# One layer of adj @ (adj.T @ e) on one core: W applied to clipped, unscaled rows, and t copied to the quadrants shift by shift

## The diff under test

`relu` now reads the centred rows, before they are scaled by 1/std; TensorE turns and multiplies these unscaled rows. VectorE scales the clipped rows by 1/std itself and scales the product with W by 1/std times the diagonal. The four W transfers are issued behind two x loads, ahead of the third x load and the first adjacency group. The copies of t to the quadrants are cut into 32 copies of 32x128 instead of 8 of 32x512 and 4 of 32x256; the 8 that fill `t_own` come first, then one shift after another, and `sum_main` waits before each shift for the copies of that shift alone, and takes shift 0 from `t_own` (two buffers now). The orders on ScalarE, VectorE and TensorE in the first stage change with it: `keep_up` runs 22 matmuls in all instead of 33, and three groups of panel 1 instead of four go ahead of the first `sum_main`.

```diff
@@ -191,6 +192,10 @@
         def ego_rows(u):
             return EGO[:, u * BANK:(u + 1) * BANK]
 
+        def clipped_rows(u):
+            k = 6 + u % 2
+            return EGO[:, k * BANK:(k + 1) * BANK]
+
         diag_rows = rest_kept[0:GROUPS, 7 * BANK:8 * BANK]
 
         FREE = sets[:, set_slot(LAST - 2, 1), :]
@@ -203,6 +208,13 @@
         def reps(p):
 
             return last_rep if p == LAST else t_rep
+
+        def own(p):
+            return t_own[:, p % 2, :, :]
+
+        def t_of(p, n, q):
+
+            return reps(p)[:, q * SUB:(q + 1) * SUB, :] if n else own(p)
 
         def ego_work(k):
             return rest_kept[:, k * BANK:(k + 1) * BANK]
@@ -262,12 +274,12 @@
 
             load_x(0)
             load_x(1)
-            load_x(2)
-            natural(0, 0)
             sp.wait_ge(w_zeroed, 1)
             for s, Wm in enumerate((W_u, W_i)):
                 for half in range(2):
                     sp.dma_start(w_blk[half * D:(half + 1) * D, s, half * D:(half + 1) * D], Wm[:, :]).then_inc(w_in, 16)
+            load_x(2)
+            natural(0, 0)
             natural(0, 1)
             load_x(3)
             natural(0, 2)
@@ -400,8 +412,12 @@
                 nc.scalar.activation(ego_work(4 + u % 2), h_ps[u][:, :], ACT.Copy).then_inc(egoT_ready, 1)
 
             def relu(u):
-                act.wait_ge(normed, u + 1)
-                nc.scalar.activation(ego_rows(u), ego_work(u % 2), ACT.Relu).then_inc(ego_ready, 1)
+
+                act.wait_ge(centred, u + 1)
+                if u >= 2:
+                    act.wait_ge(ego_turned, u - 1)
+                    act.wait_ge(ego_ready, u - 1)
+                nc.scalar.activation(clipped_rows(u), ego_work(u % 2), ACT.Relu).then_inc(clipped, 1)
 
             def take_diag():
                 act.wait_ge(diag_turned, 1)
...
@@ -440,38 +456,40 @@
                     act.wait_ge(rest_summed, LAST)
                 elif p:
                     act.wait_ge(main_done, MAIN_TILES * p)
-                for a in range(NQ):
-                    for dh in range(DH):
-                        last = nc.scalar.activation(reps(p)[a * Q:(a + 1) * Q, :, dh * Q:(dh + 1) * Q],
-                                                    tT_sb[dh * Q:(dh + 1) * Q, :].rearrange("c (k d) -> c k d", d=Q), ACT.Copy)
-                last.then_inc(reps_ready, 1)
-                act.wait_ge(reps_ready, p + 1)
-                for a in range(NQ):
-                    part = slice(a * Q, (a + 1) * Q)
-                    last = nc.scalar.activation(t_own[part, :, :], reps(p)[part, a * SUB:(a + 1) * SUB, :], ACT.Copy)
-                last.then_inc(own_ready, 1)
-
+                    act.wait_ge(rest_summed, p)
+                for n, s in enumerate(SHIFTS):
+                    for a in range(NQ):
+                        q = shifted(a, s)
+                        for dh in range(DH):
+                            src = tT_sb[dh * Q:(dh + 1) * Q, q * SEG:(q + 1) * SEG].rearrange("c (k d) -> c k d", d=Q)
+                            dst = t_of(p, n, q)[a * Q:(a + 1) * Q, :, dh * Q:(dh + 1) * Q]
+                            last = nc.scalar.activation(dst, src, ACT.Copy)
+                    if n:
+                        last.then_inc(reps_ready, 1)
+                    else:
+                        last.then_inc(own_ready, 1)
+
+            relu(0)
             squares(0)
+            relu(1)
+            egoT_copy(0)
             root(0)
             squares(1)
-            relu(0)
-            egoT_copy(0)
+            take_diag()
+            egoT_copy(1)
+            relu(2)
...
@@ -552,8 +570,13 @@
             def norm(n):
                 dve.wait_ge(rooted, n + 1)
                 link(nc.vector.reciprocal(stats[:, n, 4, :], stats[:, n, 3, :]))
-                c = rows64(ego_work(n % 2))
-                nc.vector.tensor_tensor(c, c, per_row(stats[:, n, 4, :]), ALU.mult).then_inc(normed, 1)
+                if n == 0:
+                    dve.wait_ge(diag_ready, 1)
+                nc.vector.tensor_tensor(stats[:, n, 0, :], stats[:, n, 4, :], diag_sb[:, n * UB:(n + 1) * UB],
+                                        ALU.mult).then_inc(row_scale, 1)
+                dve.wait_ge(clipped, n + 1)
+                nc.vector.tensor_tensor(rows64(ego_rows(n)), rows64(clipped_rows(n)), per_row(stats[:, n, 4, :]),
+                                        ALU.mult).then_inc(ego_ready, 1)
 
             def scale_diag():
                 dve.wait_ge(diag_in, 16 * 4)
@@ -566,9 +589,9 @@
                 scaled = rows64(ego_work(6))
                 if u:
                     dve.wait_ge(e_ready, u)
-                else:
-                    dve.wait_ge(diag_ready, 1)
-                link(nc.vector.tensor_tensor(scaled, y, per_row(diag_sb[:, u * UB:(u + 1) * UB]), ALU.mult))
+                dve.wait_ge(row_scale, u + 1)
+                link(nc.vector.tensor_tensor(scaled, y, per_row(stats[:, u, 0, :]), ALU.mult))
+                dve.wait_ge(ego_ready, u + 1)
                 nc.vector.tensor_tensor(unit(e_sb, u), rows64(ego_rows(u)), scaled, ALU.add).then_inc(e_ready, 1)
 
             def turn(p, g):
...
@@ -670,10 +693,10 @@
         @block.tensor
         def _(pe):
             def turn_ego(u):
-                pe.wait_ge(ego_ready, u + 1)
+                pe.wait_ge(clipped, u + 1)
                 for j in range(RB):
                     last = nc.tensor.transpose(h_ps[u][:, j * P:(j + 1) * P],
-                                               ego_rows(u)[:, j * P:(j + 1) * P], ident[:, :])
+                                               clipped_rows(u)[:, j * P:(j + 1) * P], ident[:, :])
                 last.then_inc(ego_turned, 1)
 
             def turn_diag():
...
@@ -734,8 +757,11 @@
 
             def sum_main(p):
                 pe.wait_ge(turned, 2 * SET_GROUPS * (p + 1))
-                pe.wait_ge(reps_ready, p + 1)
                 for n, s in enumerate(SHIFTS):
+                    if n:
+                        pe.wait_ge(reps_ready, (NQ - 1) * p + n)
+                    else:
+                        pe.wait_ge(own_ready, p + 1)
                     for b in range(SUB):
                         for a in range(NQ):
                             q = shifted(a, s)
@@ -743,7 +769,7 @@
                             column = q * SEG + b * Q
                             for j in range(2):
                                 last = nc.tensor.matmul(h_ps[a][j * D:(j + 1) * D, :],
-                                                        reps(p)[part, q * SUB + b, :],
+                                                        t_of(p, n, q)[part, b, :],
                                                         set_rows(p, j)[part, :, column:column + Q],
                                                         start=(p == 0 and n == 0 and b == 0), stop=True,
                                                         skip_group_check=True)
@@ -756,25 +782,24 @@
                 for _ in range(count):
                     nc.tensor.matmul(spare_ps[:, 0:P], ident[:, :], ident[:, :], start=True, stop=True)
 
-            keep_up(22)
+            keep_up(10)
             turn_ego(0)
+            keep_up(2)
             pe.wait_ge(w_in, 16 * 4)
+            times_W(0)
+            turn_ego(1)
+            turn_diag()
             keep_up(4)
-            times_W(0)
-            turn_diag()
-            keep_up(2)
-            turn_ego(1)
-            keep_up(3)
             times_W(1)
-            keep_up(2)
+            turn_ego(2)
+            keep_up(6)
             sum_t(0, 0)
-            turn_ego(2)
+            times_W(2)
             sum_t(0, 1)
-            times_W(2)
+            turn_ego(3)
             sum_t(0, 2)
-            turn_ego(3)
+            times_W(3)
             sum_t(0, 3)
-            times_W(3)
 
             pe.wait_ge(diag_ready, 1)
             turn_ego(4)
@@ -784,11 +809,11 @@
             for g in range(2 * (PAIRS - 2), GROUPS):
                 sum_t(0, g)
 
-            for g in range(4):
+            for g in range(3):
                 sum_t(1, g)
             sum_main(0)
             sum_rest(0)
-            for g in range(4, GROUPS):
+            for g in range(3, GROUPS):
                 sum_t(1, g)
             for p in range(1, LAST):
                 for g in t_order(p + 1):
```

More of the change, by code:

```diff
@@ L74, in gnn_layer_kernel @@
         t_rep = sb("t_rep", [P, NQ * SUB, D])
-        t_own = sb("t_own", [P, SUB, D])
+        t_own = sb("t_own", [P, 2, SUB, D])
         ident = sb("ident", [P, P])
@@ L108, in gnn_layer_kernel @@
         rooted = sem("rooted")
-        normed = sem("normed")
+        clipped = sem("clipped")
+        row_scale = sem("row_scale")
         root_warmed = sem("root_warmed")
@@ L431, in take_odd @@
                 if p:
-                    act.wait_ge(reps_ready, p)
+                    act.wait_ge(reps_ready, (NQ - 1) * p)
                 nc.scalar.activation(tT_sb[:, :], tT_ps[p % 2][D:2 * D, :], ACT.Copy).then_inc(odd_taken, 1)
```

(57 more changed lines are left out.)

## The program it belongs to

```python
h = jnp.maximum(_layernorm(x, axis=-1), 0.0)             # x: 5120 x 64, adj: 5120 x 5120
u = par_u[0] * par_u[1] * (diag_u[:, None] * h[:2048] @ W_u) + h[:2048]
i = par_i[0] * par_i[1] * (diag_i[:, None] * h[2048:] @ W_i) + h[2048:]
e = jnp.concatenate([u, i], axis=0)
t = adj.T @ e
g = adj @ t
out = (g - mean(g)) * rsqrt(var(g) + 1e-5) * ln_gamma + ln_beta + h
return x + out
```

## Baseline

| | |
|---|---|
| time, median of 3 | 386.07 us |
| the profiled execution's own time | 387.03 us |
| its span in the trace | 385.2 us |
| TensorE busy | 372.3 us (97%) |
| VectorE, ScalarE, GpSimd busy | 266.6, 175.6, 102.4 us |
| TensorE waits for adjacency loads, total | 3.2 us in 4 waits |
| bytes moved | 108.16 MB, 281 GB/s over the span |
| DMA rate from 0 to 2 us, 2 to 3 us, 10 to 20 us, 20 to 31 us | 4, 235, 381, 387 GB/s |
| granted TensorE clock from 0 to 370 us | 1.00 |

### Its profile

How to read it: one execution, slowest core, us unless ns; L and a number is a source line. 1 busy time by engine, 2 the same in 40 slices (tenths; PEclk the granted TensorE clock), 3 DMA queues, 4 the chain that set the end, 5 groups by cost and what they waited for, 6 DMA issues and landing times.

```text
span 385.2 us, 8280 instructions
## 1 busy us (share of the span) xinstructions
PE 372.3 (97%) x3730; PEld 143.9 (37%) x3730; DVE 266.6 (69%) x183; ACT 175.6 (46%) x248; POOL 102.4 (27%) x105
## 2 busy tenths in 40 slices
PE   7999799999999999999999999999999999999992
PEld 7743133333333343333334333332333343334451
DVE  5999858999678837854992787478358927860445
ACT  3532940870843366064508514460644176039232
POOL 1002930732800260053008003400620070044004
PEclk9999999999999999999999999999999999999997
DMA  7999999999389929975993999399669929700004
GB/s 260 380 387 386 386 386 386 387 380 387 139 288 389 386 77 388 388 272 187 382 387 141 339 387 365 110 381 386 220 223 388 386 103 372 277 2 3 3 2 136
DMA packets 56283, 108.16 MB, mean 281 GB/s; under 512 B 2478, under 2 KB 5038, under 8 KB 56248
## 3 DMA queue, kind: packets, MB, share of 16 engines
q1 hardware_dynamic: 55776, 107.42, 76.5%
q10 hardware_dynamic: 472, 0.22, 0.2%
HBM read 106.32 MB, written 1.31 MB: 279 GB/s over the span
## 4 chain that ended last, share of the span: by engine, by line
PE 82%; SPq 8%; DMA 7%; DVE 1%; issue 1%; ACT 0%
PE two_ps L745 36%; PE two_ps L704 35%; PE two_ps L715 9%; DMA sets<-in_adj_dram 7%; SPq L261 7%; PE two_ps L729 1%; SPq L257 1%; SPq L270 1%; DVE x_sb L667 0%; DVE sets L650 0%; DVE sets L638 0%; ACT sets L501 0%; DVE stats L647 0%; DVE stats L643 0%
## 5 line engine op out<-in xcount | busy, mean ns | idle before, releaser
L577 DVE STREAM_TRANSPOSE sets<-sets 128x2048 f32<-128x2048 f32 x80 | 177.8, 2278 | 28.1 <-PE two_ps L704 28.1
L704 PE MATMUL two_ps<-sets,e_sb 128*64 128x512 f32 x656 | 146.9, 595 | 3.2 <-DMA sets<-in_adj_dram 3.2
L348 POOL COPY rest_kept<-rest 32x1024 f32<-32x1024 f32 x72 | 74.6, 1036 | 210.9 <-PE two_ps L715 207.2
L745 PE MATMUL two_ps<-sets,t_rep 32*64 32x512 f32 x2304 | 125.9, 589 | 0.0
L584 DVE STREAM_TRANSPOSE rest_kept<-rest_kept 128x2048 f32<-128x2048 f32 x20 | 45.0, 2288 | 70.5 <-POOL rest_kept L348 50.4
L421 ACT ACTIVATE rest_kept<-rest 32x1024 f32<-32x1024 f32 x72 | 75.9, 1054 | 35.4 <-PE two_ps L715 34.6
L704 PEld LDWEIGHTS two_ps<-sets,e_sb 128*64 128x64 f32 x656 | 45.1, 137 | 98.5 <-issue 85.6
L745 PEld LDWEIGHTS two_ps<-sets,t_rep 32*64 32x64 f32 x2304 | 50.3, 132 | 74.9 <-issue 74.1
L445 ACT ACTIVATE t_rep<-tT_sb 32x512 f32<-32x512 f32 x72 | 45.2, 628 | 42.0 <-PE two_ps L745 39.4
L433 ACT ACTIVATE tT_sb<-two_ps 64x512 f32<-64x512 f32 x10 | 5.9, 594 | 82.8 <-PE two_ps L704 82.8
L715 PE MATMUL two_ps<-rest_kept,t_own 128*64 128x512 f32 x160 | 36.4, 594 | 0.0
(11 more groups left out here) (52 smaller groups left out, 113.9 us busy)
## 6 DMA issues: line engine op xcount, KB each, us to landing
sets<-in_adj_dram SPq DMA_DIRECT2D x82, 1024.0 KB, 14.1
rest<-in_adj_dram SPq DMA_DIRECT2D x18, 1024.0 KB, 7.6
x_sb<-in_x_dram SPq DMA_DIRECT2D x5, 256.0 KB, 4.5
out_dram<-x_sb SPq DMA_DIRECT2D x9, 128.0 KB, 1.8
out_dram<-x_sb ACTq DMA_DIRECT2D x1, 128.0 KB, 2.0
sets<-in_L_gnn_W_u_dram SPq DMA_DIRECT2D x2, 16.0 KB, 5.3
sets<-in_L_gnn_W_i_dram SPq DMA_DIRECT2D x2, 16.0 KB, 5.0
gamma_sb<-in_L_gnn_ln_gamma_dram ACTq DMA_DIRECT2D x1, 32.0 KB, 5.3
```

The lines of the kernel that those rows point to most:

```text
L348: pool.tensor_copy(dst, src).then_inc(moved_pool, 1)
L577: nc.vector.transpose(tile, tile).then_inc(turned, 1)
L704: last = nc.tensor.matmul(tT_ps[p % 2][half * D:(half + 1) * D, :], e_sb[:, g * RB + r, :], nat_rows(p, g)[:, r, :], start=(g == 0 and r < ...
L745: last = nc.tensor.matmul(h_ps[a][j * D:(j + 1) * D, :], reps(p)[part, q * SUB + b, :], set_rows(p, j)[part, :, column:column + Q], start= ...
```

## Timing with the edit

Change in run time: +0.4%.

The changed kernel takes 388.74 us (median of 20 runs, 387.86 to 389.96), the kernel before, run beside it, 386.78 us (20 runs, 385.49 to 389.92). The ratio is 1.004, 95% interval 1.0024 to 1.0055: slower by 2.0 us. The profiled execution of after took 389.90 us against 387.03 us, so the two traces stand 2.9 us apart, somewhat more than the medians.

A forecast was written before the change was run, and what follows sets the result against it. Adjacency loads at 387 GB/s pace the first 49 us, then TensorE, always busy, sets the end. 386.1 + 1.0 (later main sum) + 1.7 (one group fewer ahead) = 388.8 us; predicted 388.7, range 386.2 to 389.7.

The forecast's parts named there:

- the DMA engines would run dry for about 2 us: First stage: four W transfers take the queue 2.6 us, the two x loads ahead cover about 1.4 us of transfer.
- every later landing come so much later: First stage: landings move by about 2 us; the last group of panel 0 lands at 38.2 instead of 36.2.
- the main sum would begin behind VectorE's last two transposes: First main sum on TensorE: transposes end near 50.0 instead of 47.93, start at 50.0 instead of 49.01, +1.0 us.
- the earlier readiness of a quarter of the copies would be hidden: First main sum: a quarter of the copies is ready at 48, the full set before at 48.7; transposes end later.
- 1.73 us for the group of the t sums that no longer goes ahead: TensorE, panel 1: the main sum starts with one group fewer behind it, costing 17.32/10 = 1.73 us.
- a step that was 0.7 us too large: Whole kernel: the predicted slowdown, +1.0 us later start and +1.7 us for the group, added to 386.1 us.
- Row statistics and steady panels: Faster row statistics buy nothing, since loads pace the first stage; steady panels have more slack than the copies' added time.
- as forecast: Steady panels: the 32 smaller copies take perhaps 10 us instead of 6.8.

## Afterwards

### Why the prediction was right, and where its sum was not

**The main cause.** The kernel became slower by 2.0 us (388.74 against 386.78) because the four small W transfers were issued ahead of the third x load and the first adjacency group. Set into the kernel before with nothing else changed, this order cost 1.6 us (388.23 against 386.62, ratio 1.0051, interval 1.0023 to 1.0079); with it in place, the group moved behind the main sum adds nothing that the times can tell (388.74 against 388.40 us with four groups again). The changed kernel with the old order and the four groups put back, and TensorE's clock kept up by 11 more identity matmuls, took 387.07 against 386.84 us, ratio 1.0003. But the two costs are not a sum. The moved group costs by itself too: the kernel before with three groups took 389.44 against 386.14 us, and the changed kernel with only the W transfers late again and the clock kept took 390.10 against 386.84. So putting W back alone would not have mended the change; both had to go back.

**The mechanism.** The prediction said that the DMA engines would run dry for about 2 us and every later landing come so much later. In the trace of the changed kernel the rate is 30 GB/s from 4 to 5 us and 71 from 5 to 6, where the kernel before moved 250 and 371; ScalarE's moves, which wait for the last group of the first panel, begin at 37.91 instead of 36.17 us. So the delay is 1.74 us in this pair of traces. With W late that start is not fixed: four traces have it between 36.17 and 37.96 us, with W early four have it between 37.66 and 37.91. By these traces the order of the queue costs its full 1.7 us only against an execution in which the issues of W went through quickly. The small transfers cost the queue 2.5 us of issuing and carry 64 KB in all, so the issuing alone holds them to 26 GB/s. The Trainium skill, in "DMA: Bandwidth & Descriptors", Bandwidth, Measured, says of transfers issued from GpSimd that those under 64 KB are dominated by their descriptors; the 30 GB/s from 4 to 5 us agree with a low rate for 16 KB transfers, but here the issues of 0.6 us each on SyncE already account for it.

**What carried it to TensorE.** The prediction said that the main sum would begin behind VectorE's last two transposes, at 50.0 instead of 49.01 us, and that the earlier readiness of a quarter of the copies would be hidden. TensorE began at 49.73, after 1.78 us of waiting for those transposes, while the copies it needed were complete at 47.88. The order of events was right, and the start came 0.3 us earlier than forecast, since the landings moved 1.74 and not 2.

**The sum, and where luck helped.** The prediction then added 1.73 us for the group of the t sums that no longer goes ahead, and came to 388.8, 2.7 us above before. By the traces the same sum is 0.72 + 1.73 = 2.45 us, so its terms held, and the lag where the next panel's sums end is 2.45 us. The times say 2.0; the remaining 0.45 us are not traced to a place. That forecast (388.7) and median (388.74) agree to 0.04 us is luck: the kernel before, run beside it, took 386.78 us and not 386.07, which made up for a step that was 0.7 us too large. Nor can 1.73 us be read as what moving the group costs. With the landings late the fourth group lands late too, so that with it ahead the main sum begins at 50.34 us. The same work done, the changed kernel stands at 51.46: 1.1 us by the traces, and in the times nothing that can be told from zero (388.40 us with four groups again, ratio 1.0038 against 1.0040).

**What the prediction left out.** It counted the moved group as work only. Without the new copies it also leaves TensorE idle ahead of the main sum, and the clock can fall behind that. The kernel before with three groups took 389.44 against 386.14 us, and with the early W transfers as well 390.40. In the one trace of the former TensorE waited 3.10 us ahead of the main sum and the clock held there; in that of the latter TensorE waits 2.67 us for the copies, the granted clock falls to 0.50, and the first main sum takes 15.69 us instead of 13.99. With the copies shift by shift the wait is 1.78 us, the clock holds in the trace, and the whole change takes 388.74. The prediction called the gain of the copies hidden; against a kernel with four groups ahead that is so, against one with three the new copies and orders together are worth 0.5%.

**Row statistics and steady panels.** Both were said to be off the path. With the order of the queue and the group put back the rest of the change gives 1.0003 (0.9971 to 1.0035), so this held within 1.4 us. The small copies took 0.31 us each, 9.9 us for 32, as forecast. One side effect was not seen: VectorE's new order finishes the rows of e later, so that its first transposes end at 42.6 us instead of 40.5. Its first scale now waits for the diagonal, which TensorE turns only behind the first product with W; so the new order needs W early. With the late landings of the changed kernel VectorE still waits 1.24 us for t. With W late again and the wait for W filled with identity matmuls it stands idle for 2.51 us for the diagonal, and sets the start of the main sum itself: it came to the sum of t 0.6 us after ScalarE had its part ready, and the main sum began at 49.13 us instead of the 48.0 that was expected of that run (the other 0.5 is a later landing in that execution).

**What stays open.** The changed kernel with W late, three groups and the clock kept in the first stage took 390.10 us against 386.84, where its trace accounts for 388.1 to 388.7. The kernel before with three groups alone took 3.3 us more, where its work accounts for 1.4. In both the mean granted clock of the executions is lower (0.992 against the changed kernel's 0.996, and 0.990 against 0.996 of the kernel before beside it), which is worth up to 1.5 and 2.2 us as an estimate. So the clock is the likely cause, but no trace shows a typical such execution. The one of the kernel before with three groups is its slowest: the clock fell to 0.50 in it behind a wait of 2.4 us for W and held behind the 3.10 us ahead of the main sum. Why the last two issues of W take 1.2 to 1.3 us in some executions and 1.8 to 2.4 in others stays open too.

### What to carry to other kernels

In a stage paced by loads, keep enough bytes queued ahead of a series of small transfers to cover the time that issuing them takes; here 64 KB moved to the front cost the stream 0.7 MB. Put an edit back together with what was built on it: here the new order of VectorE and the smaller number of fillers were harmless only while W came early. Before trusting that work moved behind an idle stretch costs only its own duration, ask what that stretch does to TensorE's clock. When a term of the sum is a start that becomes earlier because less lies ahead of it, take the same landing delays for both alternatives before subtracting.

### What the runs showed of the hardware that was not expected

The granted clock did not follow the length of the idle stretch alone. Ahead of the first main sum it held at 1.00 behind 1.78, 2.38 and 3.10 us of waiting in three traces, and fell to 0.50 behind 2.67, 2.67 and 4.39 us in three others. Where TensorE waited for W it fell with 2.4, 2.5 and 2.8 us. Behind the waits ahead of the main sum each fall cost 1.7 us: 15.69 against 13.99 for 256 matmuls, twice 5.39 against 3.69 for 64. The 11 identity matmuls that kept the clock up in the first stage were worth 2.4 us between two kernels that differ in nothing else (389.42 and 387.07 us). Behind 2.08 us of waiting for a load at 270 us eight matmuls took 3.59 instead of 1.94 us, though TensorE had been busy nearly all of the 200 us before.

Four transfers of 16 KB took SyncE's queue 2.5 us, and its last two took 1.24 to 1.32 us in three executions with W late and 1.77 to 2.41 us in three others, though the queue's program is the same in all six.
